# Moving a bias, per-row chains and a row sum between engines in an attention and feed-forward block

## What was changed

In the attention, the first two gate products of a group's four move from before the scan to behind it, and the other two from behind the scan to behind the product with the previous group's output. In the feed-forward, VectorE computes `PSUM * row scale + bias` in place in PSUM (`bv_gin`), with the bias broadcast to 128 partitions, and GELU reads that without a scale; the one-row matmuls, the transpose and the row copy are gone. PSUM has three slots of 1024 in place of two. The variance, mean-square and output-scale chains run on GpSimd (`bg_front`, `bg_back`), as does the sum of rows and second bias. VectorE's work is put in a new order, and the queue issues the second transpose ahead of the store. Semaphore declarations are left out of the diff.

```diff
@@ -680,16 +680,13 @@
                         av_r(e, g + 1)
                     if 0 <= g + 2 < NG:
                         av_conv(e, g + 2)
-                    if tail and oc in (1, 2):
-                        av_u(e, t - 1, 4 * (oc - 1))
-                        av_u(e, t - 1, 4 * (oc - 1) + 1)
                     if oc == 6 and t + 1 < NT:
                         av_den(e, t + 1)
                     if 0 <= g < NG:
                         av_scan(e, g)
                     if tail and oc in (1, 2):
-                        av_u(e, t - 1, 4 * (oc - 1) + 2)
-                        av_u(e, t - 1, 4 * (oc - 1) + 3)
+                        av_u(e, t - 1, 4 * (oc - 1))
+                        av_u(e, t - 1, 4 * (oc - 1) + 1)
                     if tail and oc in (3, 4):
                         for q in range(4 * (oc - 3), 4 * (oc - 3) + 2):
                             av_res(e, t - 1, q)
@@ -701,6 +698,9 @@
                         av_yg(e, g - 1)
                     if tail and oc == 0:
                         av_sarg(e, t - 1)
+                    if tail and oc in (1, 2):
+                        av_u(e, t - 1, 4 * (oc - 1) + 2)
+                        av_u(e, t - 1, 4 * (oc - 1) + 3)
                     if tail and oc in (3, 4):
                         for q in range(4 * (oc - 3) + 2, 4 * (oc - 3) + 4):
                             av_res(e, t - 1, q)
...
-            psIa = SB.enter_context(nc.psum_tensor("psIa", [128, 128], BF16))
-            b1_r = sb("b1_r", (1, FF), BF16, SB)
+            b1B = sb("b1B", (128, FF), BF16, SB)
...
-            psY = SB.enter_context(nc.psum_tensor("psH", [128, 2048], F32))
+            psY = SB.enter_context(nc.psum_tensor("psH", [128, 3 * D], F32))
...
+            def rsqrt_pool(e, c, dst, src, tmp, tmp2):
+                e.tensor_scalar(out=col(c, dst).bitcast(I32), in0=col(c, src).bitcast(I32),
+                                scalar1=-0.5, scalar2=float(0x5F3759DF),
+                                op0=ALU.mult, op1=ALU.add)
+                e.tensor_scalar(out=col(c, tmp), in0=col(c, src), scalar1=-0.5,
+                                scalar2=None, op0=ALU.mult)
+                e.drain()
+                for it in range(2):
+                    e.tensor_scalar(out=col(c, tmp2), in0=col(c, dst),
+                                    scalar1=col(c, dst), scalar2=col(c, tmp),
+                                    op0=ALU.mult, op1=ALU.mult)
+                    e.drain()
+                    e.tensor_scalar(out=col(c, dst), in0=col(c, tmp2), scalar1=1.5,
+                                    scalar2=col(c, dst), op0=ALU.add, op1=ALU.mult)
+                    if it == 0:
+                        e.drain()
+
+            def bg_front(e, u):
+                x = xs[u % NXS]
+                c = cB[u % 4]
+                e.wait_ge(v_bn, u + 1)
+                e.tensor_scalar(out=col(c, 2), in0=col(c, 1), scalar1=EPS,
+                                scalar2=None, op0=ALU.add)
+                e.drain()
+                rsqrt_pool(e, c, 3, 2, 4, 5)
+                e.drain().then_inc(g_rs, 1)
+                e.wait_ge(v_h, u + 1)
+                e.tensor_tensor(out=x[:], in0=x[:], in1=b2gbB[:], op=ALU.add) \
+                    .then_inc(g_x, 1)
+                e.wait_ge(a_sq1, u + 1)
+                e.tensor_scalar(out=col(c, 11), in0=col(c, 10), scalar1=1.0 / D,
+                                scalar2=EPS, op0=ALU.mult, op1=ALU.add)
+                e.drain()
+                rsqrt_pool(e, c, 12, 11, 4, 5)
+                e.wait_ge(v_q1, u + 1)
+                e.drain()
+                e.tensor_scalar(out=col(c, 13), in0=col(c, 7), scalar1=col(c, 12),
+                                scalar2=col(smallc, 0), op0=ALU.mult, op1=ALU.mult)
+                e.drain().then_inc(g_al, 1)
+
+            def bg_back(e, u):
+                c = cB[u % 4]
+                e.wait_ge(a_sq2, 4 * u + 4)
+                e.tensor_tensor(out=c[:, 18:20], in0=c[:, 20:22], in1=c[:, 22:24],
+                                op=ALU.add)
+                e.drain()
+                e.tensor_tensor(out=col(c, 18), in0=col(c, 18), in1=col(c, 19),
+                                op=ALU.add)
+                e.drain()
+                e.tensor_scalar(out=col(c, 19), in0=col(c, 18), scalar1=1.0 / FF,
+                                scalar2=EPS, op0=ALU.mult, op1=ALU.add)
+                e.drain()
+                rsqrt_pool(e, c, 24, 19, 25, 27)
+                e.wait_ge(v_q2, u + 1)
+                e.drain()
+                e.tensor_scalar(out=col(c, 26), in0=col(c, 16), scalar1=col(c, 24),
+                                scalar2=col(smallc, 2), op0=ALU.mult, op1=ALU.mult)
+                e.drain().then_inc(g_be, 1)
+
             def b_gpsimd(e):
                 e.wait_ge(v_res, 8 * NT)
                 e.wait_ge(d_st[0], 64 * NT)
@@ -1163,8 +1222,16 @@
                 for i, dst in enumerate((sbB, cb1B, gb_bf, b2gbB)):
                     e.dma_start(out=dst[:], in_=rowsd[i:i + 1, :].broadcast_to([128, D])) \
                         .then_inc(d_b1, 16)
-                e.dma_start(out=b1_r[:], in_=ap["b1"]).then_inc(d_b1, 16)
+                e.dma_start(out=b1B[:], in_=ap["b1"].broadcast_to([128, FF])) \
+                    .then_inc(d_b1, 16)
                 e.dma_start(out=ones_f[:], in_=ap["ones_f"]).then_inc(d_b1, 16)
+                e.wait_ge(d_b1, 96)
+                e.wait_ge(wq_sc, 2)
+                bg_front(e, 0)
+                for i in range(NU):
+                    if i + 1 < NU:
+                        bg_front(e, i + 1)
+                    bg_back(e, i)
 
 
...
                     if i + 1 < NU:
                         b_t1(e, i + 1)
+                    if i < NU:
+                        b_t2(e, i)
                     if i:
                         b_store(e, i - 1)
-                    if i < NU:
-                        b_t2(e, i)
                     if i and i - 1 + NXS < NU:
                         b_load(e, i - 1 + NXS)
                 for s in range(min(NXS, NU)):
                     e.wait_ge(d_out[s], 16 * ((NU - 1 - s) // NXS + 1))
 
 
-            def rsqrt_col(e, c, dst, src, tmp, tmp2):
...
+            def slot(u, p):
+                k = (4 * u + p) % 3
+                return psY[:, k * D:(k + 1) * D]
+
+            def bv_stats(e, u):
                 x = xs[u % NXS]
                 c = cB[u % 4]
                 e.wait_ge(d_m[u % NXS], 16 * (u // NXS + 1))
@@ -1249,19 +1300,23 @@
                 e.bn_stats(out=bnst[:, 6:12], in_=x[:, 512:1024])
                 e.drain()
                 e.bn_aggr(out=c[:, 0:2], in_=bnst[:, 0:12])
-                e.drain()
-                e.tensor_scalar(out=col(c, 2), in0=col(c, 1), scalar1=EPS,
-                                scalar2=None, op0=ALU.add)
-                e.drain()
-                rsqrt_col(e, c, 3, 2, 4, 5)
+                e.drain().then_inc(v_bn, 1)
+
+            def bv_ln(e, u):
+                x = xs[u % NXS]
+                c = cB[u % 4]
                 if u:
                     e.wait_ge(a_sq1, u)
                 e.scalar_tensor_tensor(out=hln[:], in0=x[:], scalar=col(c, 0),
                                        in1=cb1B[:], op0=ALU.subtract, op1=ALU.mult)
                 e.drain()
+                e.wait_ge(g_rs, u + 1)
                 e.scalar_tensor_tensor(out=hln[:], in0=hln[:], scalar=col(c, 3),
                                        in1=sbB[:], op0=ALU.mult, op1=ALU.add)
                 e.drain().then_inc(v_h, 1)
+
+            def bv_q1(e, u):
+                c = cB[u % 4]
                 e.reduce_max(out=col(c, 6), in_=hln[:], axis=AX,
                              apply_absolute_value=True)
                 e.drain()
@@ -1273,32 +1328,24 @@
                 e.drain()
                 e.tensor_scalar(out=q1h[:].bitcast(BF16), in0=q1h[:], scalar1=-1536.0,
                                 scalar2=None, op0=ALU.add)
-                e.tensor_tensor(out=x[:], in0=x[:], in1=b2gbB[:], op=ALU.add)
                 e.drain().then_inc(v_q1, 1)
-                e.wait_ge(a_sq1, u + 1)
...
+
+            def bv_gin(e, u, p):
+                e.wait_ge(p_h, 4 * u + p + 1)
+                e.wait_ge(g_al, u + 1)
+                e.scalar_tensor_tensor(out=slot(u, p), in0=slot(u, p),
+                                       scalar=col(cB[u % 4], 13),
+                                       in1=b1B[:, p * D:(p + 1) * D],
+                                       op0=ALU.mult, op1=ALU.add)
+                e.drain().then_inc(v_gin, 1)
+
+            def bv_max(e, u, p):
+                e.wait_ge(a_g, 4 * u + p + 1)
+                e.reduce_max(out=col(cB[u % 4], 28 + p), in_=h_act[:, p * D:(p + 1) * D],
+                             axis=AX, apply_absolute_value=True)
 
             def bv_back(e, u):
                 c = cB[u % 4]
-                for p in range(4):
-                    e.wait_ge(a_g, 4 * u + p + 1)
```

(101 more changed lines are left out.)

## What the kernel has to compute

```python
h = _layernorm(x, axis=-1) * (1 + ca) + sa
x = x + ga * _L0_attn_ref(h, ...)     # scan over rows, gate, output projection
h = _layernorm(x, axis=-1) * (1 + cb) + sb
x = x + gb * _L0_ffn_ref(h, w1, b1, w2, b2)

def bitlinear(x, w, b):
    xq = act_quant(rmsnorm(x))        # per row, to 8-bit integers
    wq = weight_quant(w)              # to -1, 0, 1 times one scale
    return jnp.einsum('bsd,fd->bsf', xq, wq) + b
def _L0_ffn_ref(x, w1, b1, w2, b2):   # 1024 -> 4096 -> 1024
    h = bitlinear(x, w1, b1)
    h = jax.nn.gelu(h, approximate=False)
    return bitlinear(h, w2, b2)
```

## The kernel as it stood

| what | value |
|---|---|
| median of 3 timed runs (lowest to highest) | 3051.11 us (3049.4 to 3051.48) |
| the profiled execution's own time | 3047.03 us |
| its span on the slowest core | 3045.4 us |
| TensorE, VectorE, ScalarE, GpSimd busy | 2249.5, 2052.4, 1695.4, 539.8 us |
| stretch of the feed-forward, 2300 to 2900 us: granted clock | 1.00 of full speed (2.4 GHz) |

### Profiler output for the unedited kernel

One profiled execution on the slowest core, in us unless ns is written; L12 is line 12 of the kernel. 1 busy time (PEld: TensorE's weight loads), 2 busy tenths in 40 slices (PEclk: granted clock), 3 DMA queues, 4 the chain that ended last, 5 costly groups with the idle time before them and its releaser, 6 DMA issues.

```text
span 3045.4 us, 30916 instructions; the slowest of 8 cores (3024.2 to 3045.4 us)
## 1 busy us (share of the span) xinstructions
PE 2249.5 (74%) x8778; PEld 919.0 (30%) x8778; DVE 2052.4 (67%) x2985; ACT 1695.4 (56%) x1774; POOL 539.8 (18%) x666
## 2 busy tenths in 40 slices
PE   5846677676786767767677540049999999999998
PEld 0212233232232223333333210014434344443433
DVE  0238768776777777776876727787767767676763
ACT  0158887887877878778787604623232333323231
POOL 0014452432422415223253000000000000000000
PEclk8868789887887888888888765569999999999999
DMA  9600102002011020110100147403333333333232
GB/s 255 225 32 0 36 0 75 10 4 81 1 39 46 0 76 9 28 57 0 56 1 18 38 129 255 162 9 75 71 82 66 91 66 89 68 75 81 63 84 52
DMA packets 212054, 198.31 MB, mean 65 GB/s; under 512 B 171880, under 2 KB 172025, under 8 KB 207790
## 3 DMA queue, kind: packets, MB, share of 16 engines
q1 hardware_dynamic: 208942, 185.98, 22.6%
q0 software_dynamic: 2944, 10.36, 1.4%
HBM read 125.33 MB, written 33.57 MB: 52 GB/s over the span
## 4 chain that ended last, share of the span: by engine, by line
PE 53%; DVE 13%; ACT 11%; DMA 7%; DVEq 6%; issue 5%; ACTq 3%; SPq 2%; POOL 1%; POOLq 0%
PE psH L1404 15%; PE psO L1421 15%; PE psZg L901 5%; DVE So L634 4%; PE psQ L932 4%; DMA xmid<-xr 3%; PE psZv L882 3%; PE psH L1407 3%; ACT sq L798 2%; PE psR L283 2%; DMA wst<-w1T 2%; PE psZg L893 1%; ACT hbf L725 1%; DVEq L626 1%; DVEq L604 1%
## 5 line engine op out<-in xcount | busy, mean ns | idle before, releaser
L1404 PE MATMUL psH<-w1q,q1f 128*128 128x512 bf16 x2048 | 489.7, 382 | 1.1 <-ACT iar L1360 1.1
L1421 PE MATMUL psO<-w2q,q2f 128*128 128x512 bf16 x2048 | 454.4, 380 | 9.5 <-DMA q2f<-q2h 9.5
L1367 ACT ACTIVATE h_act<-psH,cB 128x1024 bf16<-128x1024 f32 x128 | 142.6, 1114 | 478.3 <-PE psH L1407 471.4
L489 POOL TENSOR_SCALAR dg<-identb,wcv_sb 128x128 f32<-128x128 bf16 x256 | 319.2, 1261 | 40.9 <-DVEq L417 24.5
L932 PE MATMUL psQ<-sq,gs_sb 128*32 128x512 bf16 x512 | 187.2, 532 | 172.6 <-ACT sq L798 172.6
L634 DVE TENSOR_TENSOR_SCAN So<-mask,psm 128x2063 bf16<-128x2063 bf16 x64 | 285.3, 4458 | 9.0
L1421 PEld LDWEIGHTS psO<-w2q,q2f 128*128 128x128 bf16 x2048 | 195.7, 98 | 247.3 <-issue 19.2
L901 PE MATMUL psZg<-zg,dg 128*128 128x512 f32 x512 | 258.3, 650 | 13.7 <-POOLq L482 13.7
L478 POOL COPY zv<-halo 128x3 f32<-128x3 f32 x64 | 95.8, 1497 | 961.2 <-ACT zg L752 961.2
L1404 PEld LDWEIGHTS psH<-w1q,q1f 128*128 128x128 bf16 x2048 | 182.4, 98 | 243.2 <-issue 56.4
L764 ACT ACTIVATE tb<-phi 128x2048 f32<-128x2048 f32 x64 | 121.9, 1905 | 144.1 <-DVE phi L592 144.1
(11 more groups left out here) (188 smaller groups left out, 3496.5 us busy)
## 6 DMA issues: line engine op xcount, KB each, us to landing
wmh<-wmod SPq DMA_DIRECT2D x16, 1536.0 KB, 24.3
x_sb<-x SPq DMA_DIRECT2D x32, 512.0 KB, 6.0
xr<-x SPq DMA_DIRECT2D x64, 256.0 KB, 3.2
xmid<-xr SPq DMA_DIRECT2D x64, 256.0 KB, 3.4
wst<-w1T SPq DMA_DIRECT2D x16, 1024.0 KB, 5.4
wst<-w2T SPq DMA_DIRECT2D x16, 1024.0 KB, 6.1
x_sb<-xmid SPq DMA_DIRECT2D x32, 512.0 KB, 3.8
out<-x_sb SPq DMA_DIRECT2D x32, 512.0 KB, 3.0
```

The lines of the kernel that those rows point to most:

```text
L489: i = e.tensor_scalar(out=dg_sb[G % 2][:, d * 128:(d + 1) * 128], in0=ident[:], scalar1=wcv_sb[:, (8 + oc) * 4 + d: (8 + oc) * 4 + d + 1], ...
L1367: e.activation(out=h_act[:, p * D:(p + 1) * D], in_=psY[:, (p % 2) * D:(p % 2) * D + D], func=AF.Gelu, scale=col(cB[u % 4], 13))
L1404: e.matmul(ph, q1f[:, fc * 128:(fc + 1) * 128], w1q[:, fc * FF + n0:fc * FF + n0 + 512], start=(fc == 0), stop=False)
L1421: i = e.matmul(ph, q2f[:, fc * 128:(fc + 1) * 128], w2q[:, fc * D + nn * 512:fc * D + (nn + 1) * 512], start=(fc == 0), stop=(fc == 31))
```

## On the chip

The edit saved 5.8% of the run time.

The changed kernel takes 2875.57 us (median); the ratio to the kernel before is 0.9422, with a 95% interval of 0.9403 to 0.944: 176 us less. The prediction was 2905 us with a range of 2855 to 2985.

A forecast was written before the change was run, and what follows sets the result against it. The prediction took TensorE as the limit of the feed-forward. From 3051 us it took 95 for the feed-forward and 50 for the attention, about 2906; it expected 2905 us, between 2855 and 2985.

The forecast's parts named there:

- The bias matmuls: Feed-forward: each bias matmul holds full TensorE 0.41 us; 3.5 us per tile with the transpose, 112 us over 32 tiles.
- The deduction of 17 us for VectorE's wait: Feed-forward: VectorE waits for GpSimd's first chain inside its normalisation, so 95 us are counted of the 112.
- GpSimd's load: Feed-forward: one 128x1024 sum at 10 us and 25 small operations at 0.5 us, 23 us per tile, under 28.
- The case that would have made the kernel slower: Feed-forward: 25 GpSimd operations at 1.26 us plus the sum, 42 us per tile, about 3320 us; chance of slower 0.07.
- VectorE's budget: Feed-forward: VectorE gains four PSUM sums, 5.1 us per tile, sheds about as much or more; some 22 of 28 us busy.
- The attention: Attention: VectorE's 112 us wait before the gate products is covered behind the scan; less than half counted, 50 us.

## Review

### Why the prediction was right, and which terms were off

The prediction said about 146 us less, 95 from the feed-forward and 50 from the attention; 176 were measured, 110 and 55 in those stretches, and some 9 in a stretch that it left out.

**The bias matmuls: right, and the main cause.** The prediction took TensorE as the limit of the feed-forward and counted 0.41 us for each one-row matmul, 3.5 us per tile with the transpose. (Its tile of 31.6 us was 600 us divided by 19; the second products start 31.27 us apart, and the forecast does not hang on that.) The tile went from 31.27 to 27.63 us, 3.64 less, on a TensorE that is busy throughout in both kernels at a granted clock of 1.00, the level of 2.4 GHz. With nothing but the one-row matmuls put back into the changed kernel, the tile took 31.02 us, the stretch from the first second product to the end 972 us in place of 871, and the kernel 2971 to 2975 us: 101 of the 110 us are the time of these matmuls on TensorE. The other 9 fit the transpose, as a second product took 14.08 us with it in the kernel before and 13.81 without it after. In the kernel before, a matmul with one row of the contraction had a recorded mean of 385 ns, one with 128 rows 380: fewer rows did not make it shorter (2300 to 2900 us; the count, then the busy us and the mean ns):

```profile
L1404 PE MATMUL psH<-w1q,q1f 128*128 128x512 bf16 x1239 | 294.2, 380 | 0.0
...
L1407 PE MATMUL psH<-b_r,iar 1*128 1x512 bf16 x155 | 59.7, 385 | 0.0
```

The Trainium skill says the same of a short contraction on the page TensorE: Matmul & The Clock Gate, in the table of "Why this matters for your kernels" (one matmul with K=32 takes the time of K=128), and the recorded durations of this trace agree down to one row. But a one-row matmul held TensorE about twice as long as one more weight matmul would: the weight matmuls start 0.216 us apart (64 in 13.82 us), while a one-row matmul starts 0.31 us after the one ahead of it and the next starts 0.32 us after that, which adds 0.42 us for each. What opens these two gaps no run shows.

**The deduction of 17 us for VectorE's wait: wrong.** The prediction let VectorE's wait for GpSimd's first chain take part of the gain. That wait is there, 25.7 us over 31 tiles, but it lies in VectorE's slack: in the changed kernel VectorE also waits 2.6 us for the second product at the start of a tile such as that at 2373 us, and TensorE has no gap between tiles. The whole 3.5 us per tile were to be had, and 3.64 came.

**GpSimd's load: the right side, by a wrong price.** The prediction scaled the 1.26 us of a 128x128 operation to 10 us for the 128x1024 sum and came to 23 us per tile. The sum took 2.35 us and GpSimd was busy 11.8 us per tile. VectorE's own sum of the same shape took 1.22 us in the kernel before, so GpSimd takes 1.93 times as long for it. On the page GPSIMD Engine Reference, section "Elementwise — side-by-side cycle accounting", the Trainium skill has 4497 against 2293 ns for a sum of 2048 elements per partition, 1.96 times; the trace agrees, at 1024 elements. The case that would have made the kernel slower, each small operation at 1.26 us, did not come: the 152 of the costliest line had a mean of 0.72 us, and the integer step 0.19.

**VectorE's budget: right that it matters.** The prediction held that the sums in PSUM fit on VectorE because the chains leave it, at some 22 us busy per tile; it was busy 310.43 of 400 us, 21.4 of a tile's 27.63. With the chains and the row sum on VectorE as well, the tile took 32.0 us, longer than in the kernel before, TensorE was busy 536 of 600 us, and the kernel took 3003.9 us in place of 2875.6. So in this order of the work the bias could leave TensorE at a gain only because GpSimd took other work off VectorE: without that, the 110 us of the feed-forward turn into a loss of 22 us (1003 us from the first second product to the end, 981 in the kernel before), and what remains of the gain is about the attention's share.

**The attention: right, and near in size.** The prediction covered VectorE's wait ahead of the gate products by the scan and counted 50 us, less than half of the wait. VectorE's wait there went from 124.3 to 19.3 us; of the 105 us, 39 came back as a wait for the output projection (4.8 to 43.4 us), since VectorE now arrives there before TensorE. The prediction gave another reason for counting less than half, that ScalarE has little idle time; that this held the gain back is not shown, as between 420 and 1700 us on core 0 ScalarE was busy 1016 of 1280 us before and 1045 after. Alone, this move saved 62 us (2989.2 us, ratio 0.9799, interval 0.978 to 0.9819); with it taken out of the change, the kernel took 2924.0 us in one execution, 48 more.

**A third place was missed.** Between the attention and the first second product the kernel before had VectorE stand 20.8 us: it needed the sum of squares of the first tile, and ScalarE delivers that after its 16 operations on the second weight (30.4 us in one piece in the changed kernel). That chain is now GpSimd's, which waits 21.4 us in its place, and VectorE goes on to finish the second weight. On the slowest core this stretch is only 9 us shorter (12 by the median of the cores), as the loading of the weights ahead of it grew longer on all cores (from the last residual sum to the last sum over a weight piece, 142.9 us before and 153.5 after on core 6, 143.7 and 148.5 on core 1). No run undoes this alone. But with all of GpSimd's work on VectorE, and the first tile's mean-square chain called behind the second weight, the part from the last sum over a weight piece to the first second product took 103 us, against 118 in the kernel before and 99 in the change: most of that gain comes from where the chain stands in VectorE's order, and not from GpSimd. The loading took 147 to 156 us with the feed-forward alone changed and 143 to 147 with the attention alone changed (142 to 145 before), so most of its growth goes with the feed-forward's change. Why it grew was not tried; the bias now is read 128 times over in that stretch, and no run takes that away alone.

### What to carry to other kernels

A matmul with a single row is not a cheap one: here it held a full TensorE for 0.42 us, about twice as long as one more matmul with 128 rows would. Where TensorE is full and another engine has room, a bias belongs on that other engine. Make the room first, and price it by the whole chain with its gaps: the same change without the move to GpSimd was slower in the feed-forward than the kernel before (32.0 us per tile against 31.27). A wait of an engine for an operand that another engine delivers late can be covered by the long independent work that follows it, but look where the engine arrives early next: over a third of that gain (39 of 105 us) came back as a new wait.

### What the runs showed of the hardware that was not expected

Small GpSimd operations stretch beside some of VectorE's operations. In the changed kernel the same 128x1 operation took 0.34 us and, 0.95 us later, 1.38 us, beside a VectorE operation on two operands in SBUF that ran from 2378.71 to 2380.01 us:

```profile
2377.81 0.34 POOL L1167 TENSOR_SCALAR cB<-cB 128x1 f32<-128x1 f32 x1 [0.17 <-issue]
2378.71 1.30 DVE L1310 SCALAR_TENSOR_TENSOR hln<-x_sb,cB,cb1B 128x1024 f32<-128x1024 f32 x1 [0.19 <-issue]
2378.76 1.38 POOL L1167 TENSOR_SCALAR cB<-cB 128x1 f32<-128x1 f32 x1 [0.17 <-issue]
```

It ends 0.13 us after VectorE's operation does, and VectorE's own hardly suffers (1.30 us here, a mean of 1.285 in the kernel before). The Trainium skill states such contention on the page GPSIMD Engine Reference, section "Specifications": GpSimd shares its way to SBUF with VectorE's instructions that have two inputs there or run in a two-port mode. This pair of lines fits it, and so do others of the same GpSimd line (L1167, 152 operations between 2100 and 2800 us). The 26 beside VectorE's sum in PSUM, with one operand in SBUF, took 0.34 us each, as did the 23 beside the first quantisation's reduction (L1320), while the 26 beside the operation on two operands in SBUF took 1.11 to 1.38. So that VectorE is busy is not enough to stretch them. Nineteen beside the 128x2048 conversions that end the second quantisation (L1362) took 1.25 each; these have one operand, and whether they run in a two-port mode no view here shows.
